# Gating of both mixtures from one product per token tile, and other places for weight splits

**Trace summary.** The page is one execution under the profiler, slowest core; times in us unless marked ns, Lnnn a source line. Parts: engine busy times, 40 slices in busy tenths (PEclk is TensorE's granted clock), DMA queues, the critical chain, the costliest instruction groups (busy, mean ns, idle before and its releaser), DMA issues.

```text
span 469.1 us, 8014 instructions
## 1 busy us (share of the span) xinstructions
PE 368.8 (79%) x3185; PEld 282.1 (60%) x3185; DVE 282.4 (60%) x536; ACT 241.8 (52%) x401; POOL 81.3 (17%) x76
## 2 busy tenths in 40 slices
PE   4998997951774957779989974789997879999333
PEld 2978984851232634546767572377767748999333
DVE  1246135565659669999896547468836866666200
ACT  2388136757373657886637660676754254443100
POOL 0000000000003000003750000672000000780273
PEclk9796588865797989999989996999999899999855
DMA  8990000000000000013732000121000001431322
GB/s 296 410 397 8 1 1 0 1 0 5 2 1 22 24 22 24 24 47 77 215 92 68 24 22 13 44 74 31 24 24 11 25 22 35 107 89 36 101 60 63
DMA packets 25418, 29.83 MB, mean 64 GB/s; under 512 B 2336, under 2 KB 20896, under 8 KB 25376
## 3 DMA queue, kind: packets, MB, share of 16 engines
q1 hardware_dynamic: 23328, 25.06, 15.5%
q0 software_dynamic: 2048, 4.20, 3.6%
HBM read 19.82 MB, written 9.44 MB: 62 GB/s over the span
## 4 chain that ended last, share of the span: by engine, by line
PE 52%; DVE 20%; issue 11%; ACT 8%; POOL 5%; DMA 3%; POOLq 0%; DVEq 0%; SPq 0%; ACTq 0%
PE psum L545 10%; PE psum L535 10%; PE psum L517 6%; DVE WF L992 5%; PE psum L369 3%; PE psum L376 3%; PE psum L383 3%; POOL XC L1329 2%; PE psum L653 2%; POOL SQ L1329 2%; PE psum L576 2%; DVE HTF L1130 2%; PE psum L439 2%; ACT WF L737 2%; PE psum L491 2%
## 5 line engine op out<-in xcount | busy, mean ns | idle before, releaser
L545 PE MATMUL psum<-WF,HTF 128*128 128x128 f16 x1536 | 109.7, 223 | 10.5 <-DVE HTF L1134 10.5
L545 PEld LDWEIGHTS psum<-WF,HTF 128*128 128x128 f16 x1536 | 97.6, 100 | 33.7 <-DVE HTF L1134 19.4
L535 PE MATMUL psum<-XGF,WF 128*128 128x256 f16 (+1 forms) x576 | 105.8, 312 | 6.4 <-DVE HTF L1141 3.4
L1329 POOL DMA_INDIRECT XC<-y_rows,row x32 | 32.3, 1010 | 225.8 <-DMA y_rows<-YS 217.3
L1141 DVE SCALAR_TENSOR_TENSOR HTF<-psum,HTF 128x512 f16<-128x512 f32 x64 | 44.1, 690 | 38.9 <-ACT HTF L830 38.6
L815 ACT ACTIVATE H<-psum,sm,pre_scale 128x512 f32<-128x512 f32 x64 | 49.4, 774 | 31.3 <-PE psum L535 31.1
L830 ACT ACTIVATE HTF<-psum 128x512 f16<-128x512 f32 x64 | 38.0, 595 | 53.2 <-PE psum L535 53.2
L535 PEld LDWEIGHTS psum<-XGF,WF 128*128 128x128 f16 x576 | 51.4, 99 | 20.1 <-DVE HTF L1141 4.6
L1134 DVE SCALAR_TENSOR_TENSOR HTF<-H,hid_scale,HTF 128x512 f16<-128x512 f32 x64 | 54.5, 852 | 5.1 <-ACT HTF L821 2.6
L784 ACT ACTIVATE XGF<-psum 128x1024 f16<-128x1024 f32 x24 | 24.5, 1021 | 39.9 <-PE psum L517 39.5
L737 ACT ACTIVATE WF<-WF,WS 128x512 f16<-128x512 f32 x48 | 31.9, 713 | 11.4 <-DVE WF L992 10.9
(11 more groups left out here) (162 smaller groups left out, 498.9 us busy)
## 6 DMA issues: line engine op xcount, KB each, us to landing
WF<-in_l1w SPq DMA_DIRECT2D x16, 512.0 KB, 14.7
WF<-in_l0w SPq DMA_DIRECT2D x8, 512.0 KB, 11.2
y_rows<-YS SPq DMA_DIRECT2D x16, 256.0 KB, 2.2
y_rows<-YS SPq DMA_DIRECT2D x32, 128.0 KB, 1.8
X<-in_x SPq DMA_DIRECT2D x2, 512.0 KB, 5.8
out<-X SPq DMA_DIRECT2D x4, 256.0 KB, 2.2
sm<-in_small SPq DMA_DIRECT2D x1, 638.5 KB, 7.8
cst<-in_const SPq DMA_DIRECT2D x1, 576.0 KB, 9.5
```

The source lines that it names most:

```text
L535: last = mm(psum[:, bank * BANK + k * L.SPU:bank * BANK + (k + 1) * L.SPU], weight(L, e, wp, (st * L.CPS + k) * P), XG[:, xp, u * L.SPU:(u ...
L545: last = mm(psum[:, bank * BANK + t * P:bank * BANK + (t + 1) * P], HT[:, v, hp, ch * L.SPU + t * P:ch * L.SPU + (t + 1) * P], weight(L, e ...
L1329: nc.gpsimd.indirect_dma_start(out=buf[:, j, :], out_offset=None, in_=src, in_offset=bass.IndirectOffsetOnAxis(ap=at[:, j:j + 1], axis=0), ...
```

**Starting point.**

| what | value |
|---|---|
| median of 3 runs | 471.75 us (468.39 to 471.94) |
| profiled execution, its own time | 470.89 us |
| its span in the trace | 469.1 us |
| TensorE (PE) busy | 368.8 us, 79% |
| VectorE (DVE) busy | 282.4 us, 60% |
| ScalarE (ACT) busy | 241.8 us, 52% |
| GpSimd (POOL) busy | 81.3 us, 17% |
| TensorE busy, 80 to 120 us | 23.05 of 40 us, granted clock 0.63 |
| TensorE busy, 320 to 360 us | 38.13 of 40 us, granted clock 1.00 |

**Reference program.**

```python
x = x + L0_conv(_ln_c(x), Wqkv, bqkv, Wln, bln)          # attention, linear in the tokens
t = _to_tokens(x)                                        # 8 images x 256 tokens, 128 channels
t = t + L0_ffn(_ln_t(t), gate_w, w1, b1, w2, b2)         # 8 experts, top 2 of the logits, hidden 512
x = _from_tokens(t, x)
x = x + L1_conv(_ln_c(x), w_sq, b_sq, w_1x1, b_1x1, w_3x3, b_3x3)
t = _to_tokens(x)
t = t + L1_ffn(_ln_t(t), w_gating, w1, w2)               # 16 experts, top 2 with a capacity
x = _from_tokens(t, x)

def _ln_t(v, eps=1e-05):
    m = jnp.mean(v, axis=-1, keepdims=True)
    s = jnp.var(v, axis=-1, keepdims=True)
    return (v - m) / jnp.sqrt(s + eps)
gate_logits = x_flat @ gate_w.T                          # first mixture; x_flat is _ln_t(t)
topk_vals, topk_idx = jax.lax.top_k(gate_logits, K)
raw_gates = softmax(einsum('bnd,de->bne', x, w_gating))  # second mixture; x is _ln_t(t)
```

**Patch.** In both mixtures' gatings a token tile of X (128 channels x 128 tokens) is now the weight operand, and a matrix of the centring matrix beside the centred gate weights is streamed through it: one product per tile gives the centred tokens, already with a token on each partition, and the logits before their scale. ScalarE squares them, VectorE sums up and scales both. The centred gate weights are made at the start. The centring, variance, spread, logits and transpose products of the gating go. All eight splits of the first mixture's experts (two before) are ordered ahead of the gating, six of them on ScalarE (two before the second group's key norms, four before the attention's output), two behind; on VectorE five among the attention's steps and three after its last. The first scales are found between the two groups' norms. The copies of low slots and the one-hots have steps of their own ("after image"), and the second mixture's first eleven splits stand at ticks 20, 23, ... 50 instead of 13, 15, ... 33.

```diff
+        def TOK(g):
+            return psum[:, 4 * g * BANK:(4 * g + 4) * BANK].rearrange("p (t n) -> p t n", t=TL)
+
 
...
         IMAGES = [f"image{b}" for b in range(IMG)]
         FIRST_IMAGES = [f"first image{b}" for b in range(IMG)]
-        GATING0 = skewed(["centre", "variance", "spread", "logits", "firsts"], LAG0)
-        BETWEEN = ["back", "back again", "centre", "variance", "spread", "squeeze", "expand", "centre again", "variance again",
-                   "spread again", "logits", "firsts", "seconds"] + IMAGES
+        GATING0 = skewed(["tokens", "moments", "masks", "firsts"], LAG0)
+        AFTER = [f"after image{b}" for b in range(IMG)]
+        FIRST_AFTER = [f"after first image{b}" for b in range(IMG)]
+        BETWEEN = ["back", "back again", "centre", "variance", "spread", "squeeze", "expand",
+                   "tokens", "moments", "logits", "masks", "firsts", "seconds"]
+        for b in range(IMG):
+            BETWEEN += [IMAGES[b], AFTER[b]]
...
         first_others = {3 + 4 * b: [(FIRST_IMAGES[b], 1)] for b in range(IMG)}
-        first_others |= {5: [("gates", 0)], 18: [("gates", 1)], 1: [("hots", 1)]}
-        BACK0 = (49, 54, 55, 56, 57, 59, 60, 61, 62, 63, 64, 65, 66, 67, 67, 67, 67)
+        for b in range(IMG):
+            first_others[5 + 4 * b] = [(FIRST_AFTER[b], 1)]
+        first_others |= {2: [("gates", 0)], 19: [("gates", 1)], 1: [("hots", 1)]}
+        BACK0 = (49, 54, 55, 56, 57, 59, 60, 61, 62, 63, 64, 65, 66) + (67,) * 8
         for t, name in zip(BACK0, BETWEEN):
             first_others[t] = first_others.get(t, []) + [(name, 0)]
-        ORDER0 = [("hots", 0)] + [(name, 0) for name in FIRST_IMAGES] + with_ticks(0, first_others)
-        BACK1 = (8, 11, 12, 13, 15, 16, 17, 19, 20, 21, 22, 23, 25, 27, 28, 29, 30)
+        ORDER0 = []
+        for b in range(IMG):
+            ORDER0 += [(FIRST_IMAGES[b], 0), (FIRST_AFTER[b], 0)]
+        ORDER0 += [("sums", 1)] + with_ticks(0, first_others)
+        BACK1 = (8, 11, 12, 13, 15, 16, 17, 19, 20, 21, 22, 23, 24, 25, 26, 27, 28, 29, 30, 31, 31)
         second_others = {1: [("gates", 0)], 9: [("sums", 2)], 35: [("gates", 1)], 54: [("back", 0)]}
         for t, name in zip(BACK1, BETWEEN):
             second_others[t] = second_others.get(t, []) + [(name, 1)]
         ORDER1 = with_ticks(1, second_others)
 
-        FIRST_SPLITS = 2
-        SPLITS = {("centre", 0): 1, ("variance", 0): 1, ("variance", 1): 1, ("logits", 0): 2, ("logits", 1): 1}
-        SQUARES = {("attention", 0): 6, ("centre", 0): 2, ("spread", 0): 2, ("firsts", 0): 6, ("firsts", 1): 6}
-        SPLITS0 = {("chunk0", 13 + 2 * n): 1 for n in range(EARLY)}
-        SQUARES0 = {}
+        FIRST_SPLITS = E0
+        SPLITS = {}
+        SQUARES = {("attention", 0): 4, ("masks", 0): 6, ("masks", 1): 6}
+        SPLITS0 = {("chunk0", 20 + 3 * n): 1 for n in range(EARLY)}
+        SQUARES0 = {("first image0", 0): 3, ("first image1", 0): 3}
         SPLITS1 = {("chunk1", 10 + n): 1 for n in range(E1 - EARLY)}
         SQUARES1 = {("chunk1", n): 2 for n in range(E1 - EARLY)}
...
+            def tokens(L, i, g):
+                pe.wait_ge(x_done[g], (2 * i + 1) * NH)
+                for h in range(NH):
+                    for j in range(h * TL // NH, (h + 1) * TL // NH):
+                        last = mm(TOK(g)[:, j, 0:P + L.E], tile(X, g, j), centre_gate[:, i, 0:P + L.E],
+                                  start=True, stop=True)
+                    last.then_inc(cen_done[g], 1)
...
             for g in range(G):
+                if g == 1:
+                    weight_sums(0)
                 pe.wait_ge(k4_ready, g + 1)
...
-            def logits(L, i, g, wg):
-                pe.wait_ge(xn_ready[g], NH * (2 * i + 2))
-                for j in range(TL):
-                    last = mm(V(g)[:, j * L.E:(j + 1) * L.E], tile(XN, g, j), wg, start=True, stop=True)
-                last.then_inc(logit_done[g], 1)
-                for j in range(TL):
-                    last = nc.tensor.transpose(U(g)[:, j * P:(j + 1) * P], tile(XN, g, j), c("ident"))
-                last.then_inc(xnT_done[g], 1)
...
 
+            def token_squares(i, g):
+                n = 2 * i + 1
+                for h in range(NH):
+                    act.wait_ge(cen_done[g], n * NH + h + 1)
+                    op(half(SQ, g, h).rearrange("p (t c) -> p t c", c=P),
+                       TOK(g)[:, h * TL // NH:(h + 1) * TL // NH, 0:P], ACT.Square).then_inc(sq_ready[g], 1)
+
             def std(n, g, eps):
                 act.wait_ge(var_done[g], n + 1)
-                op(STD[:, g, :], V(g)[:, 0:TL], ACT.Sqrt, bias=eps_of[eps]).then_inc(std_ready[g], 1)
+                if n % 2 == 0:
+                    op(STD[:, g, :], V(g)[:, 0:TL], ACT.Sqrt, bias=eps_of[eps]).then_inc(std_ready[g], 1)
+                else:
+                    op(STD[:, g, :], RSTD[:, g, :], ACT.Sqrt, bias=eps_of[eps], scale=1.0 / P
+                       ).then_inc(std_ready[g], 1)
 
...
             for g in range(G):
                 act.wait_ge(kvsum_done, g + 1)
                 op(kn[:, g, 0, :], V(g)[:, BANK:BANK + IMG], ACT.Sqrt).then_inc(kroot, 1)
-            squares(SQUARES[("attention", 0)])
+                high_weights(2 + 2 * g)
             for g in range(G):
                 act.wait_ge(attn_done, g + 1)
                 op(SQ[:, g, :], V(g), ACT.Identity, bias=s("bv")).then_inc(attn_ready, 1)
-            high_weights(FIRST_SPLITS)
+            high_weights(2)
+            squares(SQUARES[("attention", 0)])
 
             def high_tokens(i, g):
                 act.wait_ge(xnT_done[g], i + 1)
-                op(XT[:, g, 0], U(g).rearrange("p (t c) -> p t c", t=TL), ACT.Copy, scale=XS
+                op(XT[:, g, 0], XN[:, g].rearrange("p (t c) -> p t c", t=TL), ACT.Copy, scale=XS
...
             for g in range(G):
+                dve.wait_ge(kroot, g + 1)
+                link(v_.tensor_scalar(kn[:, g, 1, :], kn[:, g, 0, :], 1e-12, float(NPX) ** 0.5, ALU.max, ALU.mult))
+                link(v_.reciprocal(kn[:, g, 2, :], kn[:, g, 1, :]))
+                v_.tensor_tensor(KVN[:, g], V(g)[:, 0:IMG * P].rearrange("p (b d) -> p b d", b=IMG),
+                                 kn[:, g, 2, :].unsqueeze(2).broadcast_to([P, IMG, P]), ALU.mult).then_inc(kscaled, 1)
+                if g == 0:
+                    scales(0)
+                low_weights(1)
+            for g in range(G):
                 dve.wait_ge(qbc_done, g + 1)
                 v_.tensor_tensor(Q2[:, g, :], Q2[:, g, :], U(g), ALU.mult).then_inc(qn_ready, 1)
-            scales(0)
+                low_weights(1 + g)
             for g in range(G):
                 dve.wait_ge(proj_done, g + 1)
                 for h in range(NH):
                     v_.scalar_tensor_tensor(out=half(X, g, h), in0=U(g)[:, h * BANK:(h + 1) * BANK], scalar=s("bln"),
                                             in1=half(X, g, h), op0=ALU.add, op1=ALU.add).then_inc(x_done[g], 1)
-            low_weights(FIRST_SPLITS)
+            low_weights(FIRST_SPLITS - 5)
 
...
+            def moments(i, g):
+                dve.wait_ge(sq_ready[g], (2 * i + 2) * NH)
+                v_.tensor_reduce(RSTD[:, g, :], SQ[:, g].rearrange("p (t c) -> p t c", t=TL), AX_X, ALU.add
+                                 ).then_inc(var_done[g], 1)
+
+            def token_values(L, i, g):
+                dve.wait_ge(std_ready[g], 2 * i + 2)
+                link(v_.reciprocal(RSTD[:, g, :], STD[:, g, :]))
+                link(v_.tensor_tensor(r(g, 6, L.E), TOK(g)[:, :, P:P + L.E], wide(RSTD[:, g, :], L.E), ALU.mult))
+                v_.tensor_tensor(XN[:, g].rearrange("p (t c) -> p t c", t=TL), TOK(g)[:, :, 0:P],
+                                 wide(RSTD[:, g, :], P), ALU.mult).then_inc(xnT_done[g], 1)
 
             def one_hot(L, i, out, slots, b):
...
-                    dve.wait_ge(xg_done[g], 2 * IMG * i + 2 * b)
-                    v_.tensor_copy(xg_of(L, 1, g * IMG + b - 1), V(g).rearrange("p (q e) -> p e q", e=L.E)
+            def after_image(L, i, g, b):
+                if b % 2 == 0:
+                    dve.wait_ge(xg_done[g], 2 * IMG * i + 2 * (b + 1))
+                    v_.tensor_copy(xg_of(L, 1, g * IMG + b), V(g).rearrange("p (q e) -> p e q", e=L.E)
                                    ).then_inc(xgl_ready[g], 1)
-                if 0 < b < IMG - 1:
-                    hot(L, i, g, b + 1)
+                if b + 2 < IMG:
+                    hot(L, i, g, b + 2)
 
             def by_choice(a, E):
...
             for n, (step, g) in enumerate(GATING0):
                 low_weights(SPLITS.get(GATING0[n - 1], 0) if n > 0 else 0)
-                if step == "variance":
-                    inv_std(1, g)
-                elif step == "spread":
-                    normalised(1, g)
-                elif step == "logits":
+                if step == "moments":
+                    moments(0, g)
+                elif step == "masks":
```

(87 more changed lines are left out.)

13 lines of the change are left out of this document (2 added, 11 removed).

**Forecast.** No engine was taken as full in the first gating, where steps pass between engines; the second mixture's chain was mostly TensorE's. Gains 10 + 4.5 + 3, less 1, about 16.5 us, gave 455 us, 8 times in 10 between 445 and 466.

**After the run.** The edit saved 3.8% of the run time.

The changed kernel takes 454.01 us (median of 4 runs, 451.8 to 455.1) against 471.85 us for the kernel before (4 runs, 468.39 to 474.25). The ratio is 0.9621, with a 95% interval of 0.9551 to 0.9692: 3.1 to 4.5% faster. The profiled execution took 454.24 us, its span is 452.4 us, 16.7 us less than before.

The account below looks back on a forecast made before the run.

Parts of the forecast that it names:

- 10 us from the first gating with the attention ahead of it: First mixture: 7.5 us of VectorE splits and some 7 us of passes saved, less 4 to 5 us attention delay; net 10.
- less 1 for collisions: Whole kernel: 1 us taken off the summed gains for new collisions.
- the passes between engines shorten: First gating: passing the two groups' steps from engine to engine shortens by some 7 us over both groups.
- five splits moved out of the stretch take 7.5 us off it: First gating: five of eight experts' low halves leave the stretch, 10 x 0.75 = 7.5 us of VectorE.
- the early splits hold the attention up by 4 to 5 us: Attention: splits ahead of its output on ScalarE and VectorE, strictly in turns, should delay it by 4 to 5 us.
- the second gatings bring 4.5 and 3 us: Second mixture: 4.5 us for group 1, where TensorE sets the pace; 3 us for group 0, VectorE's masks keeping part.
- The relief of TensorE: Gatings: products and transposes that go, less the new products, relieve TensorE of some 6.7 us per group and gating.
- the new places along the first mixture bring nothing: First mixture: the eleven later splits only move along a stretch where VectorE's total stays the same; no gain.
- The rival forecast: Less-loaded TensorE gets a lower clock, attention splits delay both groups: 24 us more, 17.5 less, near 478; slower by over 1%: 0.05.

**Why the prediction was right in its total, and in which steps it was wrong.**

The time was forecast at 455 us, with 445 to 466, and is 454.01 us. That total is luck: it rests on errors that cancel. The sum was 10 us from the first gating with the attention ahead of it, 4.5 us (group 1) and 3 us (group 0) from the gatings of the second mixture, nothing from the splits that moved along the first mixture, less 1 for collisions: 16.5. By the traces the terms are 11.8, 1.3, -1.8 and 6.4, less 1.0 for the rest: 16.7.

**Main cause.** The first gating is 12.1 us shorter, 45.2 to 33.1 us from the update of X to the first dispatch product, and 9.9 us of this are there because one product per token tile replaces centring, variance, spread, logits and transposes. With those old operations put back alone, in the first mixture only, the kernel took 465.3 us instead of 454.0 and the stretch 43.1 us: by stretch and medians 10 to 11 us of the 17.8 are this one part's. The ratios to the kernel before (0.9941 and 0.9621) give 15 us, each uncertain by 3 us. The second cause is the new places of steps along the first mixture, 6.4 us.

**Right: the passes between engines shorten. Wrong: their size.** I put them at 7 us over both groups, without a row that gives this number, and the runs showed 9.9. The products that go had been priced where TensorE ran near its full clock. In the first gating of the kernel before its granted clock was 0.67, the centring took 3.62 us and not 1.72, and TensorE's busy time in the stretch fell by 19.0 us (25.3 to 6.3).

**Wrong: five splits moved out of the stretch take 7.5 us off it.** The step took VectorE's busy time in the stretch for time on its path. With all eight splits ordered early on the kernel before, and the gating's own operations unchanged, the kernel took 469.7 us at a ratio of 1.0037: no gain. VectorE had 6.7 us less to do there, and the stretch grew to 46.9 us, since the last splits and six squares of weights behind them then stood in one piece ahead of the gating's first squares. The six squares, 4.4 us of the chain, had stood ahead of the stretch before; without them the splits would by an estimate bring 2.7 us, not 7.5. A term was missing as well: the scales of the second mixture's splits, with squares of weights ahead of them, stood in the chain of this stretch for 7.1 us, and their new places were put at nothing. By the difference of two kernels with the old gating (46.9 and 43.1 us) the new places of squares and scales bring 3.9 us. The errors had opposite signs, and 14.5 us (7.5 and 7) came near to the 12.1 that are there.

**Open: the early splits hold the attention up by 4 to 5 us.** X's update began at 74.44 us instead of 74.08, but the 0.4 us is not a measured price of the splits. They did come to stand in the chain: between 54.9 and 69.6 us of the changed kernel 10.9 us of it are halves of splits, where in the kernel before it was TensorE's alone from 60 to 74 us. A higher clock may have hidden the delay: between 50 and 60 us TensorE was granted 0.84 in the changed kernel's trace and 0.50 in that of the kernel before. Of the traces with 0.50 in these 10 us, three with the changed order came to X at 76.13, 76.69 and 78.20 us, 2.1 to 4.1 us later than the kernel before, and the one with the early splits alone at 72.05 us, 2.0 us earlier. With one trace of the kernel before this isn't settled.

**Wrong: the second gatings bring 4.5 and 3 us.** The relief of TensorE is as forecast, 5.8 and 7.6 us where 6.7 were expected, but time didn't follow it. With the old gating put back in the second mixture alone the kernel took 454.2 us, the same, and its two stretches from the gating's start to the dispatch were together 0.6 us longer. (Its end ran 3.2 us faster for a reason that wasn't separated, so the equal times alone don't prove it.) The reason is to be read in the changed trace: in group 1's stretch, which I had called TensorE's, it waits 8.8 us at once for VectorE's mask (3.6 us before), so TensorE's saving turned into its own wait. First the changed kernel, then the kernel before:

```profile
PE psum L506 <- DVE mk L1037: 8.8, 1, 8.8
```

```profile
PE psum L484 <- DVE mk L1016: 3.6, 1, 3.6
```

The way to the mask is now VectorE's sum of 1024 elements (1.22 us), its scaling of as many (1.23 us), and ScalarE's high copy with a table load (2.3 us) ahead of the exponential. With only this copy moved behind the exponential, the two stretches fell by 1.85 and 1.73 us. That is where a part of the expected gain went; the whole isn't shown.

**Wrong: the new places along the first mixture bring nothing.** I counted VectorE's total for the splits, which is the same, and passed over the copies of the low parts of the dispatched tokens. From the first dispatch product to group 0's centring the kernel became 6.4 us faster (126.5 to 120.0): with the copies put back to just ahead of the next image's products the kernel took 462.8 us and the stretch grew by 4.9 us; with the eleven later splits put back to ticks 13 to 33 it took 457.1 us and the stretch grew by 2.4 us. In the kernel before, TensorE waited 11.6 us in two waits for that copy, and not once in the changed kernel. Part of the longer one, 6.7 us, goes to VectorE instructions that ran beside GpSimd products and took 2.27 and 1.72 us instead of 0.75; the change moved the step that starts these products too, which wasn't run apart. The waits of the kernel before:

```profile
PE psum L517 <- DVE XGF L1048: 11.6, 2, 6.7
```

**The rival forecast**, near 478 us, was TensorE at a lower clock and splits that hold both groups up. The lower clock came (0.61 instead of 0.67 in the first gating, 0.71 instead of 0.87 in group 0's second), but where TensorE has 6.3 us of work in 33 it costs little.

**What to carry to other kernels.**

Work of an engine in a stretch counts only where the chain of waits passes through it: 6.7 us less on VectorE gave nothing (with squares moved into the stretch, at most 2.7 us without them), while 20 us less on TensorE, which stood in the chain between most steps, gave 10. In the second mixture 16 us less on TensorE gave 0.6. A price for a product is to be taken from rows at the clock of the place where it goes. Where two engines hand a buffer back and forth, the place of the small copy in the shared order (here two ticks earlier than its reader) was worth more (4.9 us) than the arithmetic removed from both second gatings (0.6 us). And work that only fills an engine's idle time must not be put ahead of a step that the chain waits for.

**What the runs showed of the hardware that I had not expected.**

The same instructions reach the same point at different times. The changed kernel and the one with the high copy moved have one order up to 78 us, but came to the update of X at 74.44 and 78.20 us. Between 50 and 60 us TensorE was granted 0.84 of its clock in the first and 0.50 in the second, though it was busy throughout in the second:

```profile
50.00:60.00 10.00, 9.45 (x71) 9.26 (x70) 4.85 (x17) 2.90 (x6) 0.00 (x0) 0.84 0.01 2
```

```profile
50.00:60.00 10.00, 10.00 (x49) 10.00 (x49) 3.55 (x13) 2.78 (x5) 0.00 (x0) 0.50 0.01 2
```

First the changed kernel, then the one with the high copy moved. Six of the traces have the changed order up to that update: three were granted 0.84 between 50 and 60 us and reached it at 74.44 to 74.95 us, three were granted 0.50 and reached it at 76.13 to 78.20 us. What decides between the two isn't shown. Over all eight traces the update lies between 72.05 and 78.20 us. For that reason the experiments are read by stretches from one event to the next, beside the medians.

A VectorE instruction ran nine times its length beside GpSimd. In the changed kernel one scaling of 128x512 took 4.42 us, where the median of its 48 is 0.48, and it ended 0.3 us behind two elementwise products of GpSimd:

```profile
213.29 4.42 DVE L1163 TENSOR_SCALAR HTF<-H,hid_scale 128x512 f16<-128x512 f32 x1
...
213.66 1.91 POOL L1374 TENSOR_TENSOR XN<-cst,gate 128x1024 f32<-128x1024 f32 x1
...
215.52 1.90 POOL L1374 TENSOR_TENSOR rt<-cst,gate 128x1024 f32<-128x1024 f32 x1
```

The Trainium skill, "GPSIMD Engine Reference", section "1. Specifications", says that GpSimd's SBUF interfaces are shared with VectorE and names contention with instructions in a two-port mode or with two SBUF inputs. The scaling above has one input, and the trace doesn't show its mode. The kernel before has the other case: an instruction of L1134, with two inputs (H and HTF), took 4.77 us at a median of 0.75, from 238.23 to 243.00 us, beside the same two GpSimd products (238.69 to 242.44 us). That agrees with the page; no run here took the GpSimd products away.
